# Eight heads' inverse rows spread by one broadcast transfer, sixteen repetitions outermost, and gathered channels laid eight partitions apart

### What is the reference?

```python
attn = jnp.einsum('bhdi,bhdj->bhij', q, k) * temp[None]      # 8 heads, 16 channels each
attn = jax.nn.softmax(attn, axis=-1)
out = jnp.einsum('bhdj,bhij->bhdi', v, attn)
out = out.reshape(B, C, H, W)
out = jnp.einsum('oc,bchw->bohw', w_out, out) + b_out[None, :, None, None]
x = identity + out
```

### What was edited?

Channel `d` of head `hd = 4 g + i` now stands at partition `8 d + 2 i + g` of `ogc`, not at `16 hd + d`: each of the eight gathers writes 16 partitions that lie eight apart. In that layout `invw` is sixteen repetitions of the same eight rows, in the order in which they lie in DRAM. So one transfer with the pattern [16 repetitions, step 0][8 heads][1024] into all 128 partitions takes the place of two, and POOL waits for 16 on the semaphore, not 32. The rows of `w_out` are permuted in the same way before the program starts. The tables of laps are the same.

```diff
                 for hd in range(HEADS):
                     r = 32 * (hd % GH)
-                    sp.dma_start(ogc[HD * hd:HD * (hd + 1), :], og[r:r + HD, hd // GH, :]).then_inc(sem("ogc_in"), 16)
+                    sp.dma_start(ogc[NG * (hd % GH) + hd // GH::HEADS, :], og[r:r + HD, hd // GH, :]).then_inc(sem("ogc_in"), 16)
...
                 wait(sp, sem("inv3_out"), bt, 16)
-                for g in range(NG):
-                    src = inv3_dram[:, g, :].unsqueeze(1).to_broadcast([GH, HD, N])
-                    sp.dma_start(invw[64 * g:64 * (g + 1), :], src).then_inc(sem("invw_in"), 16)
+                src = inv3_dram.rearrange("i g n -> (i g) n").unsqueeze(0).to_broadcast([HD, HEADS, N])
+                sp.dma_start(invw[:], src).then_inc(sem("invw_in"), 16)
...
                 wait(pool_e, sem("ogc_in"), bt, 16 * HEADS)
-                wait(pool_e, sem("invw_in"), bt, 16 * NG)
+                wait(pool_e, sem("invw_in"), bt, 16)
...
-        "w_out": t(i["L3_w_out"]),
+        "w_out": np.ascontiguousarray(t(i["L3_w_out"]).reshape(NG, GH, HD, C).transpose(2, 1, 0, 3).reshape(C, C)),
```

### What did one profiled run look like?

How to read it: one execution, slowest core, us unless ns; L and a number is a source line. 1 busy time by engine, 2 the same in 40 slices (tenths; PEclk the granted TensorE clock), 3 DMA queues, 4 the chain that set the end, 5 groups by cost and what they waited for, 6 DMA issues and landing times.

```text
span 1600.1 us, 18778 instructions
## 1 busy us (share of the span) xinstructions
PE 1443.4 (90%) x6666; PEld 692.8 (43%) x6666; DVE 1047.4 (65%) x1920; ACT 823.1 (51%) x1530; POOL 268.1 (17%) x305
## 2 busy tenths in 40 slices
PE   7789899999999999999999999999997988796982
PEld 4546545443544445443544444443543343232330
DVE  4455495878578776868577767868685946395601
ACT  1123302666547662866367653766385726573670
POOL 6003213101220214020220223020501031100000
PEclk9889868999999999999999999999998999897995
DMA  3000023002220313030400323030403040303001
GB/s 59 13 14 2 15 38 67 14 22 46 43 52 1 80 18 71 8 80 1 75 21 28 53 36 60 1 80 1 74 7 80 1 75 8 80 1 68 27 1 41
DMA packets 31549, 58.43 MB, mean 37 GB/s; under 512 B 14679, under 2 KB 16863, under 8 KB 31457
## 3 DMA queue, kind: packets, MB, share of 16 engines
q1 hardware_dynamic: 26272, 48.31, 14.2%
q0 software_dynamic: 4160, 6.83, 2.9%
q10 hardware_dynamic: 1024, 2.10, 0.9%
HBM read 14.37 MB, written 4.50 MB: 12 GB/s over the span
## 4 chain that ended last, share of the span: by engine, by line
PE 58%; DVE 10%; DMA 10%; SPq 8%; issue 6%; ACT 6%; POOL 2%; DVEq 0%; POOLq 0%; ACTq 0%
PE ps L1451 57%; DVE mx L1396 6%; DMA invw<-inverse_sums 5%; ACT p L1125 3%; DMA qp<-q3h 3%; SPq L790 2%; SPq L766 2%; SPq L793 2%; POOL ogc L917 1%; DVE mx L1392 1%; SPq L815 1%; DMA inverse_sums<-inv 1%; DVE x L1436 1%; ACT hn L1033 1%; ACT L1125 0%
## 5 line engine op out<-in xcount | busy, mean ns | idle before, releaser
L1396 DVE TENSOR_REDUCE mx<-ps 128x1 f32<-128x512 f32 x1024 | 631.3, 680 | 108.4 <-PE ps L1451 106.7
L1125 ACT ACTIVATE p<-ps 128x512 f32<-128x512 f32 x1024 | 543.3, 600 | 261.6 <-PE ps L1451 259.6
L1451 PE MATMUL ps<-kp,qp 63*128 63x512 f32 x1024 | 335.7, 469 | 39.5 <-DMA kp<-k3l 16.5
L1451 PE MATMUL ps<-qp,kp 64*128 64x512 f32 x1024 | 351.2, 468 | 21.9 <-ACT p L1125 20.4
L1451 PEld LDWEIGHTS ps<-qp,kp 64*128 64x128 f32 x1024 | 144.7, 187 | 333.9 <-ACT p L1125 263.9
L1451 PE MATMUL ps<-p,vt 128*32 128x512 f32 x2048 | 281.4, 621 | 7.9 <-ACT p L1125 6.0
L1451 PEld LDWEIGHTS ps<-kp,qp 63*128 63x128 f32 x1024 | 153.9, 194 | 136.8 <-DVE mx L1396 62.9
L1085 ACT ACTIVATE p<-ps 128x512 f32<-128x512 f32 x128 | 76.3, 598 | 151.8 <-PE ps L1451 142.6
L950 POOL TENSOR_TENSOR acc<-acc,p 128x512 f32<-128x512 f32 x96 | 124.6, 1298 | 51.4 <-ACT p L1085 41.3
L1451 PE MATMUL ps<-p,vT 128*128 128x512 f32 x256 | 126.3, 606 | 0.0
L1392 DVE TENSOR_REDUCE mx<-ps 128x1 f32<-128x512 f32 x128 | 79.7, 682 | 35.9 <-PE ps L1451 35.9
(11 more groups left out here) (196 smaller groups left out, 1569.2 us busy)
## 6 DMA issues: line engine op xcount, KB each, us to landing
qp<-q3h SPq DMA_DIRECT2D x128, 64.0 KB, 3.4
xin<-in_x SPq DMA_DIRECT2D x8, 512.0 KB, 9.0
acc<-inverse_sums SPq DMA_DIRECT2D x16, 256.0 KB, 3.4
kp<-k3h POOLq DMA_DIRECT2D x64, 64.0 KB, 4.8
x3a<-x SPq DMA_DIRECT2D x8, 512.0 KB, 4.4
kp<-k3h SPq DMA_DIRECT2D x64, 64.0 KB, 2.5
x3b<-x3a SPq DMA_DIRECT2D x8, 512.0 KB, 3.0
ogc<-og SPq DMA_DIRECT2D x64, 64.0 KB, 2.3
```

Source lines behind the costliest of these rows:

```text
L1125: a.activation(p3[:, s % 2, i, :], ps[:, SB + (u + 1) % 3, :], ACT.Exp).then_inc(sem("p3_ready"), 1)
L1396: v.tensor_reduce(mx3[:, i, c, h:h + 1], ps[:, bank, :], AX.X, ALU.max).then_inc(sem("mx3_ready"), 1)
L1451: return nc.tensor.matmul(o, l, r, start=start, stop=stop)
```

### How fast was the old version?

| what | value |
|---|---|
| median of 3 runs | 1602.1 us (1597.19 to 1611.46) |
| profiled execution, its own time | 1602.18 us |
| its span, first to last instruction | 1600.1 us |
| busy, share of the span | TensorE 90%, VectorE 65%, ScalarE 51%, GpSimd 17% |
| mean granted TensorE clock | 0.942 of full speed |
| DMA | 58.43 MB, mean 37 GB/s |

### What was expected?

TensorE paces the windows, stalled by the late `invw` spread, which stands alone at the end. Savings of 5.1 (end), 18.9 (batches 0 to 5) and 2.8 (batch 6) sum to 26.8: 1602.2 to 1575.4 us, range 1566 to 1588.

### Did it help?

| | before | after |
|---|---|---|
| median of four runs, us | 1604.5 (1597.2 to 1611.5) | 1580.5 (1575.6 to 1581.1) |
| profiled execution, us | 1602.18 | 1581.11 |
| its span, us | 1600.1 | 1579.0 |

The account below looks back on a forecast made before the run.

Parts of the forecast that it names:

- The end: From the last batch's spread on, everything is one chain; a faster landing saves 5.1 us (bounds 4.0 to 5.8).
- a quarter of the time: Last spread's landing: the 7.0 us beyond a fixed 1.96 become 1.75 us on all engines, 3.7 in all.
- The estimate by the fit: Spread's landing as 2.0 us plus bytes by 436 GB/s: 3.2 us, making the sum 0.5 us better.
- Four engines to sixteen: The spread of `invw`: old transfers kept to four DMA engines (share 0.26); the new one uses all sixteen.
- Rival A: Spread: nothing changes, 1602 us; it may already use all engines, slowed by DRAM rows read repeatedly; chance 5%.
- The steady windows: Batches 0 to 5 around the `w_out` product: stalls and slow matmuls go, every window like batch 4's, 18.9 us less.
- Its control: Batch 4's stretch around the `w_out` product, taken as free of stall: 9.09 us.
- its 2.34 us are hidden; the additions behind it come earlier too: POOL's product L917 comes 8 to 10 us earlier, into time POOL sat waiting; additions L950 follow earlier.
- VectorE and ScalarE get no new wait: What is moved by the change: it claimed no added waiting on these two engines.
- Batch 6: Its `w_out` product: 1.74 us idle and four matmuls of 3.02 against 1.98 us, 2.8 us less (1.7 to 3.4).
- Rival B: Behind the head norm, VectorE's L1434 waits for late `acc`, giving back 8.7 us: 1584 us; chance 8%.
- Rival D: Other transfers TensorE waits for, such as `DMA qp<-q3h`, come sooner too: about 1568 us; chance 7%.

Follow-up runs that it names:

- The second pair: The changed kernel and the kernel before, each profiled once more with no edit: medians 1581.1 us and 1609.6 us, ratios 0.986 and 1.0035.

### Why was the prediction right, and where a step was wrong?

**The end: 5.1 forecast, 4.6 and 5.3 measured.** The spread's landing alone was taken at 3.7 us, inside 3.0 to 4.8; the lag is 4.37 us. The mis-sized term is "a quarter of the time": the part beyond the fixed 1.96 us fell from 7.0 to 2.4, not to 1.75. That the difference came out near the forecast all the same is in part luck: the lag of before is itself 8.97 in one execution and 10.09 in the other. The estimate by the fit in the Trainium skill (DMA: Bandwidth & Descriptors, section on the anatomy of one DMA), 3.2 us, is farther off; the page states the fit for transfers that GpSimd issues, and this one is SP's.

**Four engines to sixteen: shown.** The shares of the windows alone are about a quarter, a half and one. Rival A falls. The Trainium skill's rule that two transfers to the two partition halves both spray over all sixteen engines (DMA: Bandwidth & Descriptors, rules for kernel authors) does not hold for this pair: its share was 0.26, and that of two transfers of eight repetitions 0.52.

**The steady windows: 18.9 forecast, 17.6 and 14.8 measured.** All the idle time before the product went, in every window, as forecast. But the sixteen engines were not needed for it: a lag of up to 10 us leaves no stall either. What mattered is that the old pair took 14 to 15 us in company, 5 us more than alone. The prediction had this number in its rows and took it as a consequence of the four engines. The change does remove the old pair, so the gain is the change's; but the quarter share of the engines, by which the prediction told it, covers only what lies under 10 us. Why the old pair was slow in company stays open. Its control was also 0.1 us too long: batch 4's product ended 0.09 us before TensorE started, and with nothing in its way the stretch is 8.98.

**The step that failed** is "its 2.34 us are hidden; the additions behind it come earlier too" with "VectorE and ScalarE get no new wait". No semaphore was added, and no engine waits on one; but POOL's product and the additions now run while VectorE comes to `sg` and `spat`, and block them. The cover was counted in POOL's idle time alone, and not in what VectorE does meanwhile. Price: 55.42 against 53.5 us in the stretches, 1.9 us in one execution, and 2.9 in the other.

**Batch 6: 2.8 forecast, 2.6 and 4.1 measured.** Its idle time and its slow matmuls went together, as priced. The second pair is above the bound of 3.4, since before lost more there in that execution (2.46 us idle and 3.78 of matmuls). The control for batch 5, put at 8.66, is 8.55.

**Rival B.** `acc` is issued at 621.45 in batch 1 and used at 631.60, ten microseconds later, with a landing of 3.3 us: not late. **Rival D.** The end gave no more than its bounds, and `DMA qp<-q3h` still has 3% of the chain. `xin` landed in 3.3 to 5.0 us where it took 3.4 to 13.4, and nobody had waited for it.

**The sum.** 24.8 and 24.2 us measured by terms against 26.8. The rest of the distance, 1581.1 against 1575.4, is mostly the 3 us that this execution had lost before its first spread. An execution's scatter of that size was in the range, and not in the sum. The chance of 0.88 for faster by over 1% does not follow from its words: the forecast, D and nearly all of B would be 0.92; 0.88 takes in half of B.

### What carries over to other kernels?

Count a broadcast's cost by the outermost count of its pattern: 16 there, if need be by another layout of the consumer's rows, takes the place of 4, and a window of the profile in which the transfer is alone shows by its DMA share whether it did. When a stall goes because work on GpSimd comes earlier, look at what VectorE does in that time: here a two-input and a `tensor_scalar` operation each stood until the GpSimd instruction beside them had ended, and putting the product later, behind the additions, cost nothing. Before a transfer is made faster, ask how late it may be: here 10 us would have done in the steady windows, and only the last two batches paid for the rest.

### What was not expected of the hardware?

- The old pair of 256 KB transfers took 9.0 to 10.1 us alone, 12.5 to 13.5 with the packs behind it on the queue, and 14.3 to 15.4 with the packs and `xin`. The same bytes, on as many engines, in four transfers cut by columns took 8.6 us alone and 9.0 to 9.9 in company. Whether it is the length of a transfer or its rows, or the distance of the next one, stays open.
- Twice the engines did not halve the time: end lags of 8.0 us on four, 7.2 on eight (6.5 at most was expected) and 4.4 to 4.8 on sixteen, for the same 512 KB, in four, two and one transfers.
- `sg` took from 0.26 to 2.33 us and `spat` from 0.42 to 2.54 (batch 1 with two transfers of eight repetitions), by nothing but what GpSimd ran beside them, and wherever either took over 0.6 us, in any of the traces, `sg` ended 0.15 to 0.16 us and `spat` 0.28 to 0.29 us behind the end of a GpSimd instruction.
